# Unread bf16 products on TensorE in the last stage of a two-layer decoder

## The chip, the cores and the metric

The kernel runs on one core of a Trainium2 chip, as one program in one launch. The metric is the device time of that launch in microseconds (us). The core has a matrix engine (TensorE, PE in the rows), a vector engine (VectorE, DVE), an activation engine (ScalarE, ACT), GpSimd (POOL) and a sync engine (SyncE, SP) that issues most transfers. Each runs its own instructions in order and waits for the others on semaphores. TensorE writes into PSUM, which has eight banks of 512 floats a partition; VectorE and ScalarE read its results there. TensorE's clock is granted at one of two levels: 1.00 in the rows is 2.4 GHz, 0.50 is 1.2 GHz.

## What is computed

32 sequences of 64 rows of 128 floats pass two decoder layers, each of self attention, cross attention and a routed feed-forward part, with a layer norm behind each. Everything is float32. Cut to what matters:

```python
x = _layernorm(x + _L0_attn_ref(x, ...))
x = _layernorm(x + _L0_xattn_ref(x, ctx, ctx, ...))
x = _layernorm(x + _L0_ffn_ref(x, ...))          # 64 experts, the best 6 of a row, and a shared part
x = _layernorm(x + _L1_attn_ref(x, ...))         # self attention, one head
x = _layernorm(x + _L1_xattn_ref(x, ctx, ctx, ...))  # 16 heads of 8
x = _layernorm(x + _L1_ffn_ref(x, ...))

def _L1_ffn_ref(src, ...):      # a relative-position attention and 32 experts, the best 4 of a row
    x = _layernorm(src, ln1_g, ln1_b)
    ...
    att = softmax((ac + bd) * scale)
    src = src + einsum('bhij,bjhd->bihd', att, v) @ wo
    x2 = _layernorm(src, ln2_g, ln2_b)
    sel = sigmoid(x2 @ sel_w)
    ...                         # gate: the best 4 of sel
    h = relu(einsum('bsd,edh->bseh', x2, keys))
    return src + einsum('bseh,ehd,bse->bsd', h, values, gate)
```

## The kernel before

The 2048 rows are four groups of 512 (GROUPS), and a group is two streams of 256 rows (s is 0 or 1). The program has three stages. Stage A takes the first layer's two attentions and its routing, a group at a time. Stage B gathers the rows by expert and runs the 64 experts. Stage C, which begins at about 353 us, takes the rest: the norm behind the first layer, the second layer's self attention (S1), cross attention (X1) and relative attention (R1), the router's logits and the 32 experts of the second layer.

In stage C `pe_second` is one stream's program on TensorE, a generator that yields between its steps. `alternate` writes out the order: one step of stream 0, one step of something beside, one step of stream 1, one step beside, and so on. Group 0 runs by itself, with `pe_warm` beside: each step there is two unread products (`pe_fill(2)`, 128x512 in bf16 of `ones_b` and `warm_b` into bank 6). Then a loop of three passes runs group g + 1 with `pe_moe` of group g beside: one step is an expert's first product (line 544) and the previous expert's second (line 550); some steps are empty. Last come the experts of group 3 alone. The 32 experts of a group take fewer steps than a pass has, so from the softmax of the second half of R1 on nothing runs beside. VectorE and ScalarE have their programs in the same order of steps.

A step's data lie in four banks: `banks(s)` gives a, b, c, d = 3s, 3s + 1, 3s + 2, 6 + s. Banks 6 and 7 belong to the experts in the loop. In `pe_cross` (X1 and R1) the scores of half a stream go to a and a + 1 (`scores`, line 410), VectorE subtracts the maximum and ScalarE takes the exponential, then TensorE transposes the weights into the same banks (`turned`, line 419), multiplies them with the values into c (`weighed`, line 425), transposes the output into a (line 447) and projects it into b (line 452). VectorE adds the projection and takes the norm (`dve_ln`, lines 827 to 842, with a power on GpSimd), and `pe_xT` (line 319) transposes the normed rows into c for the next product. Line 521 computes the router's logits behind R1. Before group 0 TensorE waits for the second half of the gathered rows and issues `pe_fill(24)`.

Of the kernel before, what the change touches and what calls it, by code (L numbers as in the profile page):

```python
# [94 lines left out]
def decoder(nc, io):  # L95
    ctx = ExitStack()
    with ctx:
# [7 lines left out]
        def sem(name):  # L105
            if name not in sems:
                sems[name] = ctx.enter_context(nc.semaphore(name))
            return sems[name]
# [129 lines left out]
        def bank(k):  # L238
            return PS[:, k, :]

        def banks(s):

            return 3 * s, 3 * s + 1, 3 * s + 2, 6 + s

        def tiles(k, w=D):

            return PS[:, k, 0:ST * w].rearrange("p (t d) -> p t d", t=ST)

        def mine(s):

            return slice(ST * s, ST * s + ST), slice(SW * s, SW * s + SW)
# [11 lines left out]
        def rel_bank(a, m):  # L263

            return a + (0, 2, 1)[m % 3]
# [13 lines left out]
        X0, X1, R1 = Layer("x0", "cross"), Layer("x1", "cross"), Layer("r", "cross")  # L279
# [3 lines left out]
        def once(eng, name, u, s, per=1):  # L283

            eng.wait_ge(name, u * (STREAMS * per) + per * (s + 1))
# [11 lines left out]
        def use_self(g):  # L297
            return g + GROUPS
# [4 lines left out]
        def use_xT(g, i):  # L303
            return g * 4 + (2 * GROUPS + i)
# [10 lines left out]
        def pe_xT(pe, u_ready, s, src, use, bk):  # L315

            once(pe, *u_ready, s)
            for t in range(ST):
                last = nc.tensor.transpose(tiles(bk)[:, t, :], src[:, ST * s + t, :], ident)  # L319
            last.then_inc(sem("xT_mm"), 1)  # L320
# [35 lines left out]
        def read_out(pe, rel, s, m):  # L356

            t, r = m // 4, m % 4
            pe.wait_ge(sem("bd_ev_v" if r % 2 else "bd_ev_a"), rel * (2 * GT) + (2 * (STREAMS * t + s) + r // 2 + 1))

        def pe_cross(pe, L, u, s, rel=None):

            a, b, c, d = banks(s)
            tl, tk = mine(s)
            kv = xT[:, tk] if rel is not None else ctx2[:, SB * s:SB * s + SB, 0, :]
            mm(bank(b)[:, 0:SW], wm[L.key + "k"], kv, start=True, stop=True).then_inc(L("k_mm"), 1)  # L366
            mm(bank(a)[:, 0:SW], wm[L.key + "q"], xT[:, tk], start=True, stop=True).then_inc(L("q_mm"), 1)

            for i in range(SB):
                last = mm(PS[:, c, i * D:(i + 1) * D], ctx2[:, SB * s + i, :, :].rearrange("p j k -> p (j k)"),  # L370
                          wm[L.key + "v"], start=True, stop=True)
            last.then_inc(L("v_mm"), 1)
            yield
            yield
            once(pe, L("q_ready"), u, s)
            if rel is not None:

                once(pe, L("v_ready"), u, s, per=2)
                for t in range(ST):
                    for r in range(4):  # L380
                        m = 4 * t + r
                        if m >= 3:
                            read_out(pe, rel, s, m - 3)
                        if m == 2:
                            once(pe, L("ka_ready"), u, s)
                        if m == 0 or m >= 2:
                            pe.sem_inc(sem("passed"), 1)
                        rows = slice(64 * (r % 2), 64 * (r % 2) + 64)
                        for j in range(2):
                            last = mm(PS[64 * j:64 * j + 64, rel_bank(a, m), 0:4 * REL], qT[rows, seq_cols(s, t, j)],  # L390
                                      pexp[rows, 4 * (r // 2):4 * (r // 2) + 4, :], start=True, stop=True)
                        last.then_inc(sem("bd_mm"), 1)
                    yield
                for m in range(4 * ST - 3, 4 * ST):
                    read_out(pe, rel, s, m)
            once(pe, L("ka_ready"), u, s)
            pe.sem_inc(sem("passed"), 1)

            def weighed_from(t):

                if t:
                    tile(pe, L("o_ready"), u, t - 1, s)
                else:
                    once(pe, L("v_ready"), u, s, per=2)

            def scores(t):
                for j in range(2):
                    for f in range(HF):
                        rows = slice(64 * f, 64 * f + 64)
                        last = mm(PS[64 * j:64 * j + 64, a + f, :], qT[rows, seq_cols(s, t, j)],  # L410
                                  kexp[rows, s, :, 2 * t + j, :], start=True, stop=True)
                last.then_inc(L("s_mm"), 1)

            def turned(t):
                tile(pe, L("p_ready"), u, t, s)
                for half in range(2):
                    for n in range(4):
                        hp = 4 * half + n
                        last = nc.tensor.transpose(bank(a + half)[:, n * P:(n + 1) * P], ss[:, ST * s + t, hp * P:(hp + 1) * P], ident)  # L419
                    last.then_inc(L("pT_mm"), 1)  # L420

            def weighed(t):
                for hp in range(HP):
                    for j in range(2):
                        last = mm(PS[64 * j:64 * j + 64, c, hp * VW:(hp + 1) * VW], pT[:, s, hp, 64 * j:64 * j + 64],  # L425
                                  vexp[:, SB * s + 2 * t + j, hp, :], start=True, stop=True)
                last.then_inc(L("o_mm"), 1)

            for t in range(ST):
                if t:  # L430

                    tile(pe, L("pT_ready"), u, t - 1, s, per=2)
                    pe.sem_inc(sem("passed"), 1)
                scores(t)
                if t:
                    weighed_from(t - 1)
                    weighed(t - 1)
                yield
                turned(t)
                yield  # L440
            tile(pe, L("pT_ready"), u, ST - 1, s, per=2)
            weighed_from(ST - 1)
            weighed(ST - 1)
            yield
            tile(pe, L("o_ready"), u, ST - 1, s)
            for t in range(ST):
                last = nc.tensor.transpose(tiles(a)[:, t, :], o[:, ST * s + t, :], ident)
            last.then_inc(L("oT_mm"), 1)
            yield
            once(pe, L("oT_ready"), u, s)  # L450
            for t in range(ST):
                last = mm(tiles(b)[:, t, :], oT[:, SW * s + t * P:SW * s + (t + 1) * P], wm[L.key + "o"], start=True, stop=True)
            last.then_inc(L("proj_mm"), 1)
            yield

        def pe_first(pe, g, s):
# [43 lines left out]
        def pe_second(pe, g, s):  # L500
            a, b, c, d = banks(s)
            yield
            pe_xT(pe, (N1("ln_ready"), g), s, x, use_xT(g, 0), c)
            yield
            once(pe, sem("xT_ready"), use_xT(g, 0), s)
            yield from pe_self(pe, S1, use_self(g), s, xT)
            pe_xT(pe, (S1("ln_ready"), use_self(g)), s, x, use_xT(g, 1), c)
            yield
            once(pe, sem("xT_ready"), use_xT(g, 1), s)
            pe.wait_ge(sem("ctx_in"), g * 32 + (32 * GROUPS + 32))  # L510
            yield from pe_cross(pe, X1, use_cross(g, 0), s)
            pe_xT(pe, (X1("ln_ready"), use_cross(g, 0)), s, o, use_xT(g, 2), c)
            yield
            once(pe, sem("xT_ready"), use_xT(g, 2), s)
            once(pe, sem("ctx_self"), g, s, per=2)
            yield from pe_cross(pe, R1, use_cross(g, 1), s, rel=g)
            pe_xT(pe, (R1("ln_ready"), use_cross(g, 1)), s, o, use_xT(g, 3), c)
            yield
            once(pe, sem("xT_ready"), use_xT(g, 3), s)
            for t in range(ST):  # L520
                last = mm(tiles(a, E1)[:, t, :], xT2[:, SW * s + t * P:SW * s + (t + 1) * P], sel_w[:], start=True, stop=True)
            last.then_inc(F1("lg_mm"), 1)

        def pe_fill(n, bk=6):

# [32 lines left out]
        def _(pe):  # L558
# [13 lines left out]

            for n in range(len(NEAR)):
                pe.wait_ge(sem("near"), n + 1)
# [659 lines left out]
        def _(pool):  # L1234
# [8 lines left out]
            def scatter(g, first, last):  # L1243
                for i in range(first, last):
                    s, t, k = i // (ST * TOP0), i // TOP0, i % TOP0
                    if i == first or i % (ST * TOP0) == 0:
                        pool.wait_ge(R0("dest_ready"), STREAMS * g + s + 1)
                    G.indirect_dma_start(taken_rows, bass.IndirectOffsetOnAxis(dest[:, GT * g + t, k:k + 1], 0), tab[:, t, :], None,  # L1248
                                         bounds_check=SLOTS - 1, oob_is_err=False).then_inc(sem("scattered"), 16)
                    if g == GROUPS - 1 and i in NEAR:  # L1250
                        pool.sem_inc(sem("near"), 1)
# [36 lines left out]
WARM_TURNS = 38  # L1288
LATE_WARM_TURNS = 60
NEAR = 13, 18, 23  # L1290


def constants():
# [56 lines left out]
```

## Time and profile before

| | us |
|---|---|
| median of three runs | 1086.83 |
| lowest and highest of them | 1080.36, 1094.02 |
| the profiled execution | 1089.28 |
| its span, first to last instruction | 1087.5 |

The profile is of one execution. A row of its first part gives an engine's busy time, its share of the span and its number of instructions. The windows view gives the busy time of each engine in a stretch and the granted clock there. A row of the timeline is a run of like instructions of one engine: start, time from the first to the end of the last, engine, line and operation, what it writes and reads, how many; in brackets the idle time of the engine before it and what ended that. A float32 product stands as two records, so eight transposes of the program's 128x512 weights stand as x8. The chain of waits is followed back from the last instruction to what released each.

### The profile page before, as it was taken

How to read it: one execution, taken by the hardware profiler on the slowest of the kernel's cores; microseconds unless marked ns; L12 is line 12 of the kernel's file. 1: busy time of each engine (PE TensorE's matmuls, PEld its weight loads, DVE VectorE, ACT ScalarE, POOL GpSimd, SP SyncE). 2: the span in 40 equal slices, each digit the busy share in tenths (PEclk: the TensorE clock that was granted, in tenths of full speed). 3: DMA queues.
4: the chain of work that ended last, by engine and by line, in shares of the span. 5: the costliest groups of instructions: out<-in, count | busy, mean ns of one | idle time of the engine just before them, and what ended most of it. 6: DMA issues, size and time to landing. Idle time of an engine off the chain costs nothing.

```text
span 1087.5 us, 16710 instructions
## 1 busy us (share of the span) xinstructions
PE 809.4 (74%) x5848; PEld 535.5 (49%) x5892; DVE 622.6 (57%) x1896; ACT 373.3 (34%) x722; POOL 169.0 (16%) x196
## 2 busy tenths in 40 slices
PE   4877787877477476785786985679687678697897
PEld 3554554545166244253554554456435455444575
DVE  5565555655022355646566586656577657568566
ACT  2524333252024052521253632244442126353232
POOL 0027063260736201001001001000101000100100
PEclk9999999999789698966898995699897589899699
DMA  9401010000374500530000260000081000032000
GB/s 332 170 23 30 0 39 1 20 1 0 107 230 115 203 31 2 207 102 0 1 2 1 97 212 11 1 0 2 1 268 50 2 1 1 1 138 94 10 1 11
DMA packets 43167, 68.50 MB, mean 63 GB/s; under 512 B 24348, under 2 KB 33306, under 8 KB 41947
## 3 DMA queue, kind: packets, MB, share of 16 engines
q1 hardware_dynamic: 35355, 65.79, 18.5%
q0 software_dynamic: 5632, 0.77, 0.5%
q10 hardware_dynamic: 2112, 1.05, 0.3%
q8 instruction: 41, 0.67, 0.3%
q14 instruction: 27, 0.22, 0.1%
HBM read 39.56 MB, written 39.26 MB: 72 GB/s over the span
## 4 chain that ended last, share of the span: by engine, by line
PE 53%; DVE 26%; issue 8%; ACT 5%; POOL 4%; DMA 3%; DVEq 0%; SPq 0%; POOLq 0%; ACTq 0%
PE PS L550 10%; PE PS L544 9%; PE PS L527 7%; DVE mx L930 4%; DVE work L931 4%; PE PS L425 3%; DVE acc L1063 3%; PE PS L410 3%; DVE work L928 3%; PE PS L419 2%; PE PS L390 2%; POOL rstd L1241 2%; PE PS L319 2%; PE PS L370 2%; ACT work L669 2%
## 5 line engine op out<-in xcount | busy, mean ns | idle before, releaser
L1063 DVE SCALAR_TENSOR_TENSOR acc<-PS,gate,acc 128x128 f32<-128x128 f32 x512 | 143.9, 343 | 130.1 <-PE PS L550 130.0
L550 PEld LDWEIGHTS PS<-late,land 128*128 128x128 f32 x1024 | 144.4, 207 | 105.1 <-issue 104.2
L527 PE MATMUL PS<-warm_b,ones_b 128*128 128x512 bf16 x476 | 152.0, 419 | 27.7 <-DMA yrows<-made_rows 17.5
L550 PE MATMUL PS<-late,land 128*128 128x128 f32 x1024 | 147.8, 291 | 30.2 <-DVE acc L1063 30.2
L544 PE MATMUL PS<-xT,late 128*128 128x512 f32 x256 | 153.3, 685 | 18.8 <-ACT land L730 13.6
L1241 POOL TENSOR_TENSOR rstd<-ve,half 128x2 f32<-128x2 f32 x64 | 43.8, 701 | 794.7 <-DVE ve L832 794.7
L730 ACT ACTIVATE land<-PS 128x512 f32<-128x512 f32 x128 | 77.0, 602 | 127.9 <-PE PS L544 127.8
L1248 POOL DMA_INDIRECT taken_rows<-tab,dest x96 | 93.8, 978 | 91.8 <-DVE dest L1003 64.1
L669 ACT ACTIVATE work<-work 128x1024 f32<-128x1024 f32 x48 | 51.0, 1064 | 143.3 <-DVE work L931 143.3
L419 PE MATMUL PS<-cst,work 128*128 128x128 f32 x384 | 55.8, 292 | 38.7 <-ACT work L669 38.7
L625 ACT ACTIVATE xT<-PS 128x256 f32<-128x256 f32 x48 | 18.5, 385 | 192.0 <-PE PS L319 192.0
L527 PEld LDWEIGHTS PS<-warm_b,ones_b 128*128 128x128 bf16 x520 | 50.6, 106 | 62.7 <-issue 44.6
L419 PEld LDWEIGHTS PS<-cst,work 128*128 128x128 f32 x384 | 45.1, 149 | 51.7 <-ACT work L669 50.3
L425 PEld LDWEIGHTS PS<-vexp,work 128*64 128x64 f32 x1536 | 55.2, 154 | 28.1 <-issue 24.0
L544 PEld LDWEIGHTS PS<-xT,late 128*128 128x128 f32 x256 | 43.5, 212 | 41.8 <-ACT land L730 26.8
L410 PE MATMUL PS<-work,qT 64*64 64x512 f32 x384 | 55.5, 632 | 10.2 <-issue 10.1
L655 ACT ACTIVATE work<-PS,bkey,cst 128x256 f32<-128x256 f32 x128 | 59.6, 605 | 5.3 <-PE PS L366 5.3
L425 PE MATMUL PS<-vexp,work 128*64 128x18 f32 x1536 | 59.5, 224 | 0.0
L319 PE MATMUL PS<-cst,x 128*128 128x128 f32 x64 | 17.2, 361 | 53.6 <-DVE x L838 53.6
L930 DVE TENSOR_REDUCE mx<-PS 128x16 f32<-128x1024 f32 x32 | 39.1, 1222 | 23.6 <-PE PS L410 23.6
L676 ACT ACTIVATE work<-PS 128x512 f32<-128x512 f32 x96 | 50.2, 596 | 1.8 <-PE PS L419 1.7
L390 PE MATMUL PS<-pexp,qT 64*64 64x508 f32 x256 | 45.7, 602 | 6.5 <-ACT big L664 6.5
(176 smaller groups left out, 1086.6 us busy)
## 6 DMA issues: line engine op xcount, KB each, us to landing
relbuf<-big SPq DMA_DIRECT2D x16, 1016.0 KB, 4.6
work<-in_w SPq DMA_DIRECT2D x24, 352.0 KB, 5.0
big<-relbuf SPq DMA_DIRECT2D x32, 256.0 KB, 4.1
made_rows<-yrows SPq DMA_DIRECT2D x4, 1536.0 KB, 16.1
yrows<-made_rows SPq DMA_DIRECT2D x8, 768.0 KB, 7.1
ctx<-in_ctxT SPq DMA_DIRECT2D x16, 256.0 KB
late<-taken_rows SPq DMA_DIRECT2D x8, 402.0 KB, 6.9
taken_rows<-yrows SPq DMA_DIRECT2D x2, 1536.0 KB, 7.6
```

The costliest lines, as they stand in the source:

```text
L390: last = mm(PS[64 * j:64 * j + 64, rel_bank(a, m), 0:4 * REL], qT[rows, seq_cols(s, t, j)], pexp[rows, 4 * (r // 2):4 * (r // 2) + 4, :], ...
L410: last = mm(PS[64 * j:64 * j + 64, a + f, :], qT[rows, seq_cols(s, t, j)], kexp[rows, s, :, 2 * t + j, :], start=True, stop=True)
L419: last = nc.tensor.transpose(bank(a + half)[:, n * P:(n + 1) * P], ss[:, ST * s + t, hp * P:(hp + 1) * P], ident)
L425: last = mm(PS[64 * j:64 * j + 64, c, hp * VW:(hp + 1) * VW], pT[:, s, hp, 64 * j:64 * j + 64], vexp[:, SB * s + 2 * t + j, hp, :], start= ...
L527: mm(bank(bk), ones_b[:], warm_b[:], start=True, stop=True)
L544: mm(bank(hidden[e % n]), keys[:, e, :], xT2[:], start=True, stop=True).then_inc(F1("he_mm"), 1)
L550: last = mm(PS[:, output[(e - 1) % n], t * D:(t + 1) * D], he[:, (e - 1) % 2, t * P:(t + 1) * P], values[:, e - 1, :], start=True, stop=True)
L669: act(ss[:, ST * s + t, :], ss[:, ST * s + t, :], ACT.Exp, scale=HEAD_SCALE).then_inc(L("p_ready"), 1)
L730: act(he[:, e % 2, :], bank(hidden[e % n]), ACT.Relu).then_inc(F1("he_ready"), 1)
L930: ch(V.tensor_reduce(m, sp, AX.X, ALU.max))
L1063: last = V.scalar_tensor_tensor(acc[:, t, :], PS[:, output[(e - 1) % n], t * D:(t + 1) * D], gate[:, t, e - 1:e], acc[:, t, :], ALU.mult, ...
L1248: G.indirect_dma_start(taken_rows, bass.IndirectOffsetOnAxis(dest[:, GT * g + t, k:k + 1], 0), tab[:, t, :], None, bounds_check=SLOTS - 1, ...
```

## The change

`pe_fill(n, bank)` is issued at seven more places of stage C, once each in each of the four groups. The products are those of `pe_warm`, 128x512 in bf16, they signal nothing, and nobody reads them. Each writes a bank of the stream's own (or, at one place, of stream 0's) whose content has been read by then. Four places lie at the end of a step, in front of whatever runs beside: 24 products behind the second stream's projection of X1, 14 behind that of R1, 8 behind the second stream's first scores of R1, 8 behind the second stream's logits. Two lie ahead of the first stream's `pe_xT`: 16 ahead of the transposes of the first norm, 8 ahead of those behind S1. One, of 10, lies ahead of the second stream's `turned` of the second half of R1, behind a new wait for the first stream's first output, which has the bank that they write.

```diff
@@ pe_cross
                 if t:
                     weighed_from(t - 1)
                     weighed(t - 1)
+                if rel is not None and s and not t:
+                    pe_fill(WARM_SCORES, c)
                 yield
+                if rel is not None and s and t:
+                    tile(pe, L("o_ready"), u, 0, 0)
+                    pe_fill(WARM_SOFTMAX, banks(0)[2])
                 turned(t)
                 yield
...
             last.then_inc(L("proj_mm"), 1)
+            if s and L is not X0:
+                pe_fill(WARM_RELATIVE if rel is not None else WARM_CROSS, a)
             yield
@@ pe_second
             yield
+            if not s:
+                pe_fill(WARM_NORM, b)
             pe_xT(pe, (N1("ln_ready"), g), s, x, use_xT(g, 0), c)
             yield
             once(pe, sem("xT_ready"), use_xT(g, 0), s)
             yield from pe_self(pe, S1, use_self(g), s, xT)
+            if not s:
+                pe_fill(WARM_SELF, a)
             pe_xT(pe, (S1("ln_ready"), use_self(g)), s, x, use_xT(g, 1), c)
...
             last.then_inc(F1("lg_mm"), 1)
+            if s:
+                pe_fill(WARM_ROUTE, b)
@@
+WARM_CROSS, WARM_RELATIVE, WARM_ROUTE, WARM_NORM, WARM_SELF = 24, 14, 8, 16, 8
+WARM_SCORES, WARM_SOFTMAX = 8, 10
```

## Rows read from the trace of the kernel before

**Rows 1.** The page, part 1: TensorE's busy time, share and instructions.

```profile
PE 809.4 (74%) x5848; PEld 535.5 (49%) x5892; DVE 622.6 (57%) x1896; ACT 373.3 (34%) x722; POOL 169.0 (16%) x196
```

**Rows 2.** Windows view: busy us (count) of each engine, granted clock, DMA share.

```profile
677.90:852.00 174.10, 131.32 (x904) 88.62 (x904) 112.99 (x326) 62.62 (x120) 8.19 (x12) 0.83 0.16 51
...
830.70:868.00 37.30, 23.05 (x126) 16.64 (x127) 22.96 (x89) 6.51 (x16) 4.09 (x6) 0.50 0.03 8
...
888.70:892.00 3.30, 3.23 (x9) 2.15 (x10) 1.65 (x7) 0.98 (x2) 0.05 (x1) 0.50 0.01 2
...
939.90:949.90 10.00, 3.29 (x13) 3.06 (x14) 6.89 (x29) 0.78 (x3) 1.52 (x3) 0.50 0.00 1
...
984.20:987.40 3.20, 2.89 (x7) 1.85 (x8) 3.13 (x3) 0.26 (x1) 0.00 (x0) 0.50 0.71 178
```

**Rows 3.** Timeline of TensorE in group 0: start, us, engine, line, what.

```profile
376.51 0.38 PE L319 MATMUL PS<-cst,x 128*128 128x128 f32 x2
...
397.11 1.46 PE L527 MATMUL PS<-warm_b,ones_b 128*128 128x512 bf16 x6
...
415.20 1.09 PE L419 MATMUL PS<-cst,work 128*128 128x128 f32 x8 [1.16 <-ACT work L669]
...
431.21 1.06 PE L527 MATMUL PS<-warm_b,ones_b 128*128 128x512 bf16 x2
...
466.10 1.97 PE L419 MATMUL PS<-cst,work 128*128 128x128 f32 x8 [1.63 <-ACT work L669]
...
481.25 1.09 PE L419 MATMUL PS<-cst,work 128*128 128x128 f32 x8 [2.77 <-ACT work L669]
...
498.11 0.69 PE L319 MATMUL PS<-cst,o 128*128 128x128 f32 x2 [4.40 <-DVE o L842]
```

**Rows 4.** Timeline of VectorE in group 0.

```profile
373.83 1.28 DVE L838 TENSOR_SCALAR x<-x,mv,rstd 128x128 f32<-128x128 f32 x4 [0.69 <-POOL rstd L1241]
...
422.55 0.42 DVE L1027 TENSOR_TENSOR x<-PS,x 128x256 f32<-128x256 f32 x1 [0.45 <-PE PS L452]
...
493.31 0.42 DVE L1038 TENSOR_TENSOR src<-PS,x 128x256 f32<-128x256 f32 x1 [0.86 <-PE PS L452]
```

**Rows 5.** Timeline of TensorE, end of the second pass and the third.

```profile
810.38 2.07 PE L544 MATMUL PS<-xT,late 128*128 128x512 f32 x2 [3.19 <-ACT land L730]
...
830.55 1.95 PE L419 MATMUL PS<-cst,work 128*128 128x128 f32 x8 [3.87 <-ACT work L669]
...
832.43 3.61 PE L425 MATMUL PS<-vexp,work 128*64 128x18 f32 x64
...
835.97 1.45 PE L447 MATMUL PS<-cst,o 128*128 128x128 f32 x4
...
837.21 2.00 PE L452 MATMUL PS<-W,oT 128*128 128x128 f32 x8
...
844.04 1.36 PE L319 MATMUL PS<-cst,o 128*128 128x128 f32 x4 [4.83 <-DVE o L842]
...
845.20 1.91 PE L521 MATMUL PS<-sel_w,xT 128*128 128x32 f32 x8
...
849.54 2.07 PE L544 MATMUL PS<-xT,late 128*128 128x512 f32 x2 [2.43 <-issue]
...
862.33 1.36 PE L319 MATMUL PS<-cst,x 128*128 128x128 f32 x4 [6.24 <-DVE x L838]
...
888.77 0.69 PE L319 MATMUL PS<-cst,x 128*128 128x128 f32 x2 [3.15 <-DVE x L838]
...
946.61 2.05 PE L550 MATMUL PS<-late,land 128*128 128x128 f32 x8 [8.83 <-DVE acc L1063]
```

**Rows 6.** Timeline of VectorE at the end of the relative attention.

```profile
836.09 0.26 DVE L914 RECIPROCAL rs<-PS 128x16 f32<-128x16 f32 x1 [1.10 <-PE PS L425]
```

**Rows 7.** The chain of waits behind the first norm: start, us, what.

```profile
863.69 1.71 PE PS L544 x2
...
868.55 0.86 PE PS L544 x2
```

## The prediction, made before the changed kernel ran

> **What bounds the kernel now.** I read the busy times first, then the windows view for the last stage, then the timeline of TensorE (PE) there, and the timelines of VectorE (DVE) and the chain of waits to see whose delay counts. PE is busy 74% of the span and carries more than any other engine [rows 1]. In stage C (from 352.7 us) a pass of the loop takes 174.1 us, PE is busy for 131.3 of it and DVE for 113.0, at a mean granted clock of 0.83 [rows 2]. So PE has 43 us of waits in a pass, and part of its work runs at the lower of its two levels (0.50, which is 1.2 GHz; 1.00 is 2.4 GHz). The three passes run the same instructions; the stretch from 830 to 988 us stands for them.
>
> The reader is to see two things in the timeline of PE. First, the waits: 3.15 us before the transposes at 888.77, 3.19 before 810.38, 3.87 before 830.55, 4.83 before 844.04, 2.43 before 849.54, 6.24 before 862.33, 8.83 before 946.61 [rows 5]. Each ends with DVE or ScalarE (ACT), bar the loop's branch at 849.54. Second, what comes behind them: 0.50 from 888.7 to 892.0, from 939.9 to 949.9, from 984.2 to 987.4, and, longest, from 830.7 to 868.0 without a break [rows 2]. A wait of 1.16 us (before 415.20) leaves the products behind it fast: eight transposes take 1.09 us there; the same eight behind waits of 3.87 us, or of 1.63 us after an earlier fall, take 1.95 and 1.97 [rows 3, 5]. So long waits cost twice: themselves, and slow products behind them wherever PE is what the others wait for.
>
> **The change, part by part.** Nothing is removed or moved. Per group of 512 rows it adds 24 + 14 + 8 + 16 + 8 + 8 + 10 = 88 products of 128x512 bf16, 352 in four groups, each with its weight load on PE's own queue; no DMA, no other engine's instruction. One wait is added on PE (o_ready of stream 0 ahead of WARM_SOFTMAX); the transposes queued behind it need a later result of the same DVE sequence, so it costs nothing by itself. What a fill costs: six take 1.46 us at 397.11, of which the overlap of the last is some 0.17, so 0.216 each at the high level; the pair at 431.21, at the low level, lasts 1.06 us and so 0.43 each [rows 3]. PE takes its products in order, so a burst is free as long as it is shorter than the wait that it is put into.
>
> Bursts at the high level, beside their waits [rows 5]: SELF 8 x 0.216 = 1.73 in 3.15 us, 1.42 left; SOFTMAX 2.16 in 3.87, 1.71 left; RELATIVE 3.02 in 4.83, 1.81 left; ROUTE 1.73 in 2.43; NORM 3.46 in 6.24, 2.78 left; CROSS 5.18 in 8.83, 3.65 left (one expert's first product runs between, as before). SCORES 1.73 in 3.19, before 810.38. All fit, so the products themselves are costed at nothing in the three passes; their cover is these waits for DVE and ACT. What is left decides whether the clock is held. No row shows a wait between 1.16 us (held) and 2.77 us, before 481.25 (lost) [rows 3]; bounds are all held and none. I take up to 1.81 as held, nearer to the first, and 2.78 and 3.65 as lost.
>
> What a held clock gives, per pass:
> SELF: 888.7 to 892.0 is 3.3 us at 0.50 with PE busy 3.23 of them [rows 2], half of it 1.6.
> SOFTMAX: at 834 DVE is still busy with the norm of the expert sum; it then waits only 1.10 us for the second stream's PV product [rows 6]. So of the four low-clock blocks from 830.55 (1.95, 3.61, 1.45 and 2.00 us) not half of all 9 us comes back, but these 1.10, half of the second stream's transpose (0.35) and of its projection (0.45): 1.9.
> RELATIVE: the transposes at 844.04 and the router's logits at 845.20 last 1.36 and 1.91 us [rows 5]; DVE waits for both; with ACT's copy between them I take half of the first (0.6) and of the second stream's logits (0.4): 1.0.
> SCORES: from 984.2 to 987.4 DVE is busy for 3.13 of 3.20 us [rows 2]; PE isn't what is late there: 0.
> NORM: the low level behind 862.33 lasts until 868.0, 5.7 us, and there PE is the path: one expert's first product takes 1.71 us where the next takes 0.86 [rows 7]. The fill delays the fall but leaves 2.78 us; I take 3.3 us at the low level, as behind 888.77, instead of 5.7: half the difference, 1.2 (bounds 0 and 2.85).
> CROSS: behind 946.61 it is 3.3 us already [rows 2, 5]: 0 (bounds 0 and 1.65).
> Sum 5.7 a pass, 17.1 in three. The faster products of expert 0 and 1 ahead of NORM are not counted: DVE's norm ends 6.24 us after them either way.
>
> Group 0 runs without experts, with fills in pairs between the steps.
> SOFTMAX there: the same chain, from the second stream's transposes to DVE's read of its projection, takes 422.55 - 415.20 = 7.35 us in the cross attention (high) and 493.31 - 481.25 = 12.06 in the relative one (low) [rows 3, 4]: 4.7.
> RELATIVE, behind 498.11: 1.0 as in a pass and 0.43 for each of three pairs of fills in line: 2.3.
> SELF 1.6 as in a pass.
> SCORES: behind 466.10 eight transposes at 1.97 against 1.09, a pair of fills and the scores at the same ratio would give 2.2; but a faster PE waits longer before 466.10 (1.63 plus about 1.3), which may lose the clock again; I take a quarter, 0.6.
> NORM in group 0 has no cover: DVE's norm ends at 373.83 + 1.28 = 375.11, and the fills that are there already hold the transposes until 376.51 [rows 3, 4]. All 16 stand in front: 3.5 us lost.
> Together 5.7. At the end of the stage ROUTE stands before the last experts: 1.7 us against two first products that are slow now; taken as 0.
>
> Sum: 17.1 + 5.7 = 22.8 us. The profiled execution took 1089.3 us (span 1087.5 and 1.8 around it), which gives 1066. The runs' median is 1086.8, 2.5 lower, and one execution lies where its waits happen to fall; I leave 1066 as it is.
>
> **A rule against it.** From 830.55 to 839.2 PE works without a wait, and the clock stays at 0.50 [rows 2, 5]; two of the four blocks are transposes. The Trainium skill, TensorE: Matmul & The Clock Gate, Part 4: PE-mode transpose, says that a transpose does not count towards the raised clock as other products do. By the rows, then, SOFTMAX has to hold the clock over work that can't raise it; by that rule the transposes would be as good as a wait, and the clock would be lost behind the burst.
>
> **The rivals.**
> 1. The clock falls again behind SOFTMAX, among the transposes. For it: the 8.7 us just named. Against it: behind 415.20 the same blocks, with two fills between each, stay fast. The passes lose 1.9 + 1.0 each, and RELATIVE's 14 fills at 0.427 are 5.98 us in a wait of 4.83, 1.15 late: 22.8 - 8.7 - 3.5 = 10.6, which is 1079.
> 2. Everything is held: NORM 2.85 and CROSS 1.65 in full (1.65 + 1.65 more a pass, 9.9) and in group 0 SCORES in full and, from the slow fills at 431.21, some 2 us behind CROSS [rows 3]: 22.8 + 9.9 + 3.6 = 36, 1053. Against it: 3.65 us of wait left behind CROSS.
> 3. Slower: the bursts themselves run at the low level and end after what they wait beside. At 0.427 CROSS is 10.25 us in 8.83, SELF 3.42 in 3.15, SOFTMAX 4.27 in 3.87, RELATIVE 5.98 in 4.83, ROUTE 3.42 in 2.43, NORM 6.83 in 6.24: 1.4 + 0.3 + 0.4 + 1.15 + 1.0 + 0.6 = 4.9 a pass, 14.6 in three; group 0 adds 3.5 (NORM), 1.5 and 1.6: 21 in all, 1110 at most, if no clock is won. It decides where a mean fill is above about 0.4 us; against it, the existing bursts turn fast (376.51 follows one at the high level). Half of it with part of the gains is 1090 to 1100.
>
> **How the numbers follow.** Forecast 0.53, rival 1 0.20, rival 2 0.17, rival 3 0.10. A 2% change, about what a measurement of this kernel can tell from none, is 21.7 us, a median of 1065; the forecast's own range, 1058 to 1075, straddles it, so just over half of its chance counts as faster: 0.17 + 0.29 = 0.46. Slower by over 2% is the far end of rival 3, 0.04; the rest, 0.50, is within 2%. The range takes in rivals 1 and 2 and leaves out rival 3 and a little at both ends: 1051 to 1082.
>
> **What would show it.** In the changed profile: 352 more products at line 527's place with a mean well below 0.419 us in stage C; in a pass a clock of 1.00 from the second transposes of the relative attention to the router's logits, and behind the transposes of the norm between self and cross attention; the transposes at 376.5 in group 0 about 3.5 us later against the stage's start; a pass of some 168 us instead of 174. The prediction is wrong if 0.50 stands behind the bursts of SOFTMAX and SELF, if the waits for DVE vanish while the pass stays as long (bursts too long), or if CROSS and NORM hold the clock to the end of their waits.

## The result, and the profile after

The changed kernel takes 1078.86 us (median, 1073.31 to 1082.42) against 1088.93 for the kernel before, timed beside it: a ratio of 0.9906, interval 0.9885 to 0.9926, or 10.1 us less. Forecast was 22.8 us. The profiled execution took 1079.14 us, its span 1077.3.

The page of the changed kernel: busy times, the granted clock in 40 slices, the group of all fills.

```profile
PE 859.2 (80%) x6244; PEld 546.9 (51%) x6244; DVE 623.0 (58%) x1896; ACT 372.4 (35%) x722; POOL 169.1 (16%) x196
...
PEclk9999989999879699999899998899998889999898
...
L540 PE MATMUL PS<-warm_b,ones_b 128*128 128x512 bf16 x872 | 239.9, 402 | 24.7 <-DMA yrows<-made_rows 17.2
```

TensorE (PE) is busy 49.8 us more than in [rows 1] (where some 44 products have no record: 5848 products stand beside 5892 weight loads), the other engines as before: the fills were added, and they went into what was idle.

I cut stage C at the starts of the transposes behind the first norm (line 319), which open group 0 and each pass. From the windows view of the kernel before, the three stretches from there on are 172.2, 174.6 and 225.2 us (the last runs to the end of the span), at a granted clock of 0.85, 0.83 and 0.89; group 0 takes 139.0. The windows view of the changed kernel, with the columns of [rows 2]: group 0, a stretch of pass 1 in which the clock is low, then the passes.

```profile
375.30:508.40 133.10, 109.84 (x832) 58.66 (x830) 77.33 (x186) 47.65 (x91) 7.95 (x12) 1.00 0.26 93
...
651.80:658.60 6.80, 6.69 (x72) 5.56 (x69) 3.67 (x18) 1.26 (x4) 1.36 (x2) 0.50 0.13 41
...
508.60:680.30 171.70, 144.38 (x992) 91.95 (x992) 112.99 (x326) 62.74 (x120) 8.17 (x12) 0.93 0.16 51
680.30:851.50 171.20, 142.66 (x993) 89.88 (x993) 112.94 (x326) 62.73 (x120) 8.19 (x13) 0.94 0.17 52
851.50:1077.30 225.80, 196.45 (x1284) 131.48 (x1284) 143.67 (x452) 80.64 (x150) 8.18 (x12) 0.92 0.10 31
```

In group 0 the clock stays at 1.00, and the group, from its first transposes at 382.02 to 508.6, takes 126.6 us instead of 139.0. In passes 1 and 2 the clock rises from 0.85 and 0.83 to 0.93 and 0.94, and they are still 171.7 and 171.2 us long; the last stretch is 0.6 longer. From the start of pass 1 to the end it is 568.7 against 572.0 us. So group 0 gave 12.4 us, less the 3.8 by which its transposes start later (12.15 us behind the first fill, at 369.87, instead of 8.32 us, the first fill of before being at 368.19), and the passes gave 3.3 where 17.1 was forecast. That is 11.9; what lies ahead of the first fill, which the change does not touch, was 1.7 us longer in this execution, and the spans differ by 10.2.

The timeline of TensorE in the changed kernel, columns as in [rows 3]: group 0 up to 468.35, then places of the passes. SELF, SOFTMAX and the other names are those of the constants in the change; each stands for its burst.

```profile
369.87 12.32 PE L540 MATMUL PS<-warm_b,ones_b 128*128 128x512 bf16 x44 [17.23 <-DMA yrows<-made_rows]
382.02 0.38 PE L319 MATMUL PS<-cst,x 128*128 128x128 f32 x2
...
468.35 1.09 PE L419 MATMUL PS<-cst,work 128*128 128x128 f32 x8 [2.79 <-ACT work L682]
...
533.98 0.44 PE L319 MATMUL PS<-cst,x 128*128 128x128 f32 x2 [1.43 <-DVE x L851]
...
535.78 2.05 PE L563 MATMUL PS<-late,land 128*128 128x128 f32 x8 [0.50 <-DVE acc L1076]
...
592.15 1.13 PE L563 MATMUL PS<-late,land 128*128 128x128 f32 x8 [3.66 <-DVE acc L1076]
...
633.47 1.09 PE L419 MATMUL PS<-cst,work 128*128 128x128 f32 x8 [1.97 <-ACT work L682]
...
646.37 2.32 PE L540 MATMUL PS<-warm_b,ones_b 128*128 128x512 bf16 x10
650.40 1.09 PE L419 MATMUL PS<-cst,work 128*128 128x128 f32 x8 [1.71 <-ACT work L682]
651.42 3.36 PE L425 MATMUL PS<-vexp,work 128*64 128x18 f32 x64
654.89 1.26 PE L452 MATMUL PS<-cst,o 128*128 128x128 f32 x4
656.05 2.07 PE L457 MATMUL PS<-W,oT 128*128 128x128 f32 x8
...
680.33 1.36 PE L319 MATMUL PS<-cst,x 128*128 128x128 f32 x4 [4.27 <-DVE x L851]
...
763.59 1.31 PE L563 MATMUL PS<-late,land 128*128 128x128 f32 x8 [3.65 <-DVE acc L1076]
...
765.54 1.91 PE L557 MATMUL PS<-xT,late 128*128 128x512 f32 x2
...
821.64 1.09 PE L419 MATMUL PS<-cst,work 128*128 128x128 f32 x8 [1.71 <-ACT work L682]
822.67 2.05 PE L425 MATMUL PS<-vexp,work 128*64 128x18 f32 x64
826.14 1.18 PE L452 MATMUL PS<-cst,o 128*128 128x128 f32 x4 [1.42 <-DVE o L928]
```

The bursts fit: 1.43 is left behind SELF (533.98), 1.71 behind SOFTMAX (650.40), as worked out ahead. But behind the one the expert's eight products at 535.78 take 2.05 us, where 1.13 is the time at the high level (592.15); behind the other the transposes are still fast, and then the weighed products take 3.36 us and the projection 2.07, where 2.05 and 1.20 are to be had (the profile of `hold`, below). In pass 2 it goes otherwise: behind the same 1.43 us at SELF the eight products take 1.13 (708.38), and behind the same 1.71 at SOFTMAX the weighed products take 2.05 (822.67); there the clock falls at the next wait, 1.42 us before 826.14. Behind NORM 4.27 us are left and the clock is low: its four transposes last 1.36 us, as long as before. The second stream's transposes behind SCORES (633.47) run into a wait of 1.97 us for ScalarE that was 0.35 to 0.46 before.

### The profile page after: what moved, and what is told of

It reads as the page before. It is cut to its first block, busy times and chain, and to the rows that moved or that the text cites. A ratio compares the mean times of both kernels' runs of the same rounds, so it can differ in the third digit from the quotient of the medians.

```text
span 1077.3 us, 17458 instructions
## 1 busy us (share of the span) xinstructions
PE 859.2 (80%) x6244; PEld 546.9 (51%) x6244; DVE 623.0 (58%) x1896; ACT 372.4 (35%) x722; POOL 169.1 (16%) x196
## 4 chain that ended last, share of the span: by engine, by line
PE 52%; DVE 27%; issue 8%; ACT 6%; POOL 5%; DMA 2%; DVEq 0%; SPq 0%; POOLq 0%; ACTq 0%
PE PS L563 10%; PE PS L557 8%; PE PS L540 8%; DVE mx L943 4%; DVE work L944 4%; DVE acc L1076 3%; PE PS L410 3%; POOL rstd L1254 3%; DVE work L941 3%; PE PS L390 2%; DVE stats L840 2%; PE PS L605 2%; PE PS L425 2%; PE PS L419 2%; PE PS L370 2%
## 5 line engine op out<-in xcount | busy, mean ns | idle before, releaser
L540 PE MATMUL PS<-warm_b,ones_b 128*128 128x512 bf16 x872 | 239.9, 402 | 24.7 <-DMA yrows<-made_rows 17.2
L563 PEld LDWEIGHTS PS<-late,land 128*128 128x128 f32 x1024 | 139.9, 201 | 87.6 <-issue 86.7
L563 PE MATMUL PS<-late,land 128*128 128x128 f32 x1024 | 144.4, 287 | 15.8 <-DVE acc L1076 15.7
L557 PE MATMUL PS<-xT,late 128*128 128x512 f32 x256 | 144.2, 648 | 10.1 <-ACT land L743 8.1
L540 PEld LDWEIGHTS PS<-warm_b,ones_b 128*128 128x128 bf16 x872 | 85.2, 103 | 106.7 <-issue 55.0
L419 PE MATMUL PS<-cst,work 128*128 128x128 f32 x384 | 51.8, 278 | 34.9 <-ACT work L682 34.9
L419 PEld LDWEIGHTS PS<-cst,work 128*128 128x128 f32 x384 | 41.8, 141 | 48.8 <-ACT work L682 47.5
L425 PEld LDWEIGHTS PS<-vexp,work 128*64 128x64 f32 x1536 | 50.8, 144 | 25.6 <-issue 22.2
L425 PE MATMUL PS<-vexp,work 128*64 128x18 f32 x1536 | 55.0, 217 | 0.0
```

Source lines behind the costliest of these rows:

```text
L540: mm(bank(bk), ones_b[:], warm_b[:], start=True, stop=True)
L557: mm(bank(hidden[e % n]), keys[:, e, :], xT2[:], start=True, stop=True).then_inc(F1("he_mm"), 1)
L563: last = mm(PS[:, output[(e - 1) % n], t * D:(t + 1) * D], he[:, (e - 1) % 2, t * P:(t + 1) * P], values[:, e - 1, :], start=True, stop=True)
```

## The experiments

Two theories stood beside mine. Mine (P): the passes stay long because the clock is still lost in what the bursts leave of the waits; hold it there, and they get shorter. The first rival (R): VectorE and ScalarE set the pace of a pass, and the clock there is worth little. The second (Q): the bursts themselves stand in front of work, and less of them would be faster. Every kernel below is the changed kernel with an edit, timed beside the kernel before, whose median lay between 1088.15 and 1091.47 us; so kernels are compared by their ratios.

The results of all, with the stretches cut as above in each one's profile, which is of one execution (that of `hold` took 1055.20 us, the lowest of its six):

| kernel | median us | ratio to before (interval) | group 0 | passes 1, 2 | from pass 1 to the end |
|---|---|---|---|---|---|
| before | | 1 | 139.0 | 172.2, 174.6 | 572.0 |
| changed | 1078.86 | 0.9906 (0.9885 to 0.9926) | 126.6 | 171.7, 171.2 | 568.7 |
| group0_only | 1081.94 | 0.9922 (0.9890 to 0.9954) | 126.5 | 176.4, 172.1 | 576.4 |
| passes_only | 1085.40 | 0.9965 (0.9935 to 0.9995) | 139.0 | 169.7, 173.9 | 565.5 |
| no_norm0 | 1075.87 | 0.9867 (0.9838 to 0.9895) | 126.6 | 172.0, 174.0 | 572.1 |
| hold | 1061.35 | 0.9721 (0.9690 to 0.9753) | 126.6 | 166.1, 167.7 | 549.3 |
| hold_tail | 1074.82 | 0.9865 (0.9825 to 0.9906) | 126.6 | 170.7, 170.6 | 562.5 |
| hold_norms | 1069.72 | 0.9835 (0.9796 to 0.9874) | 126.6 | 171.7, 170.6 | 561.1 |
| hold_self | 1069.20 | 0.9827 (0.9786 to 0.9868) | 126.5 | 169.1, 169.6 | 562.1 |
| hold_no_norm0 | 1054.66 | 0.9694 (0.9656 to 0.9732) | 126.7 | 166.1, 167.8 | 549.4 |
| soft14 | 1074.77 | 0.9884 (0.9848 to 0.9920) | 126.6 | 171.4, 171.4 | 568.5 |
| no_softmax | 1075.92 | 0.9897 (0.9858 to 0.9936) | 126.7 | 171.6, 174.0 | 571.9 |
| no_scores | 1078.51 | 0.9917 (0.9881 to 0.9952) | 126.7 | 171.6, 171.2 | 566.1 |

**Where the gain lies.** `group0_only` keeps the bursts in group 0 alone, `passes_only` in the passes alone (u and g are integers in group 0, registers of the loop in a pass). The edit of the first, made at all seven places; the second has `not isinstance(u, int)`:

```diff
-                pe_fill(WARM_NORM, b)
+                burst(g, WARM_NORM, b)
...
+        def burst(u, n, bk):
+            if isinstance(u, int):
+                pe_fill(n, bk)
```

> The seven bursts in group 0 alone, none in the three passes. In the changed trace group 0 ends 8.8 us earlier against the start of its norm, although its first burst costs 3.65. Three theories on the passes: (P) the clock isn't held there, the low stretches only move; (R) the clock is held well enough, but VectorE and ScalarE set the end there; (Q) the bursts win time there and stand in the way for as much. All three give this kernel 8 to 10 us less than before, 1079 to 1081, as fast as the changed kernel within 3 us. The forecast on record (5.7 here, 17.1 in the passes) gives 5.7, 1083, and 4 us more than the changed kernel.

> The bursts in the three passes alone, none in group 0. The changed trace puts 4.2 us on the passes: 1083 to 1087 by P, R and Q. The forecast on record gives 17.1 less than before: 1072.

Group 0 alone brings 8.5 us (0.0078 of the kernel before, 1091.5 beside it), the passes alone 3.8, and the interval of the passes reaches almost to nothing. The profiles say the same: group 0 is 126.5 us with its bursts and 139.0 without. From pass 1 to the end, two kernels without a burst there, before and `group0_only`, took 572.0 and 576.4, and three with the same bursts there, the changed kernel, `no_norm0` and `passes_only`, 568.7, 572.1 and 565.5. So the 3.3 us between before and changed are no more than what such passes vary by; by the means of these five profiles the bursts won some 5 us there, by the ratios 1.7 (changed against `group0_only`) to 3.8 (`passes_only`). The forecast, 17.1, failed in the passes.

**NORM in group 0.** `no_norm0` leaves out those 16 products:

```diff
-            if not s:
+            if not s and not isinstance(g, int):
                 pe_fill(WARM_NORM, b)
```

> The changed kernel without the 16 products ahead of the first norm's transposes in group 0 (they stay in the passes). By the row of before those transposes follow a burst without a wait, so all 16 are late: 3.5 us faster than the changed kernel, 1075. If the wait there were longer in most runs than in the profiled one: no change.

The timeline of TensorE in `no_norm0`:

```profile
369.89 8.45 PE L540 MATMUL PS<-warm_b,ones_b 128*128 128x512 bf16 x27 [17.52 <-DMA yrows<-made_rows]
378.18 0.38 PE L319 MATMUL PS<-cst,x 128*128 128x128 f32 x2
```

The transposes follow the first fill by 8.29 us here and by 12.15 in the changed kernel: 3.9 us, in line with the 3.5 priced. The ratio is lower by 0.0039, or 4.2 us, though the two intervals overlap a little. Group 0 itself is 126.6 long either way, so these products buy nothing.

**Can the clock be held in the passes?** `hold` leaves group 0 as it is and sizes the bursts of the passes to what was left of the waits, with three small bursts at places that had none: PD (8, ahead of the first stream's transposes of pd in S1, where TensorE waits 2.25 us for VectorE), SC2 (8, ahead of the second stream's first `turned` in R1) and OT (6, ahead of stream 0's output transposes in R1). As NORM below, RELATIVE goes from 14 to 18, CROSS from 24 to 36, SELF from 8 to 12, in the passes alone:

```diff
+            if L.key == "s1" and not s and not isinstance(u, int):
+                pe_fill(8, b)
             once(pe, L("pd_ready"), u, s, per=2)
...
-                    pe_fill(WARM_SOFTMAX, banks(0)[2])
+                    pe_fill(WARM_SOFTMAX if isinstance(u, int) else 14, banks(0)[2])
+                if rel is not None and s and not t and not isinstance(u, int):
+                    pe_fill(8, c)
                 turned(t)
...
+            if rel is not None and not s and not isinstance(u, int):
+                pe_fill(6, a)
             tile(pe, L("o_ready"), u, ST - 1, s)
...
-                pe_fill(WARM_NORM, b)
+                pe_fill(WARM_NORM if isinstance(g, int) else 32, b)
```

> Group 0 as in the changed kernel; in the passes more bursts, sized to the waits that the changed trace shows at the high level: 14 in place of 10 ahead of the second stream's last transposes, 6 ahead of the first stream's output transposes, 8 ahead of the second stream's first transposes, 8 ahead of the self attention's transposes, 12 for 8, 18 for 14, 36 for 24, 32 for 16. P: the granted clock is 1.00 nearly through the passes and each gets some 6 us shorter: 1061. R: the clock is 1.00 and the time stays within 4 us of the changed kernel, 1075 to 1079. Q: more bursts, more in the way: 1083 or more.

1061.35 us. The windows view of `hold`, its three stretches:

```profile
504.10:670.20 166.10, 148.64 (x1047) 91.27 (x1054) 112.78 (x326) 62.69 (x120) 8.18 (x12) 0.99 0.16 53
670.20:837.90 167.70, 150.22 (x1046) 92.99 (x1055) 113.40 (x329) 62.70 (x120) 8.21 (x13) 0.98 0.16 53
837.90:1053.40 215.50, 193.20 (x1324) 126.90 (x1329) 142.72 (x450) 80.51 (x150) 8.20 (x12) 0.99 0.10 33
```

The timeline of TensorE in `hold`, the same tail of pass 1 as above from 646.37 on (of the 14, 6 and 32 products of its bursts one each has no record):

```profile
636.77 2.97 PE L546 MATMUL PS<-warm_b,ones_b 128*128 128x512 bf16 x13
640.59 1.09 PE L421 MATMUL PS<-cst,work 128*128 128x128 f32 x8 [0.85 <-ACT work L688]
641.61 2.05 PE L427 MATMUL PS<-vexp,work 128*64 128x18 f32 x64
643.82 1.24 PE L546 MATMUL PS<-warm_b,ones_b 128*128 128x512 bf16 x5 [0.16 <-issue]
645.08 0.93 PE L458 MATMUL PS<-cst,o 128*128 128x128 f32 x4
645.99 1.20 PE L463 MATMUL PS<-W,oT 128*128 128x128 f32 x8
...
652.29 0.44 PE L319 MATMUL PS<-cst,o 128*128 128x128 f32 x2 [1.21 <-DVE o L861]
...
661.62 6.85 PE L546 MATMUL PS<-warm_b,ones_b 128*128 128x512 bf16 x31
670.23 0.44 PE L319 MATMUL PS<-cst,x 128*128 128x128 f32 x2 [1.75 <-DVE x L857]
```

With 62 more products a pass than the changed kernel, it is 19.4 us shorter from pass 1 to the end, and by the ratios 0.0185, or 20.2 us, faster. Q falls, and so does R for the pass as a whole: VectorE does the same 113 us of work in a pass of 166.1 as in one of 174.6. The weighed products take 2.05 us instead of 3.36, the projection 1.20 instead of 2.07. P holds. In `hold` too the clock is not at 1.00 throughout: behind NORM the expert's product at 671.39 takes 1.92 us.

**Which part of it?** Three kernels do a third of `hold` each: `hold_tail` SOFTMAX 14, OT 6 and RELATIVE 18; `hold_norms` NORM 32 and CROSS 36; `hold_self` SELF 12, PD 8 and SC2 8.

> Of the bursts that the held kernel adds in the passes, those at the end of the relative attention alone: 14 for 10 ahead of the second stream's last transposes, 6 ahead of the first stream's output transposes, 18 for 14 behind the projection. Theory P, additive: the three places of the held kernel's 17.5 us give about 5, 5 and 7, this one 5: 1074. Rival T: the end of the relative attention is where the clock is lost, and whatever follows in the pass starts low because of it: this part alone gives 12 or more, 1067 or less. Rival S: VectorE sets the end there (it waited only 1.10 us for TensorE), so next to nothing: 1077 to 1079.

> Of the held kernel's additions, the two long bursts beside norms alone: 32 for 16 ahead of the first norm's transposes, 36 for 24 behind the cross attention's projection, in the passes. The changed trace has 5 to 7 us at the low level behind the first norm in each pass and 3.4 behind the second in one of three. P: 5 in all, 1074. T: less than 3, since the burst starts at the low level and ends late. If a burst at the low level overruns the norm (32 x 0.427 = 13.7 us): slower than 1079.

> Of the held kernel's additions, the three short ones alone: 8 ahead of the self attention's transposes, 12 for 8 ahead of the next transposes, 8 ahead of the second stream's first transposes of the relative attention. In the changed trace the clock is low there for 3.4 to 6.8 us at one or two of these places in each pass, each worth 1.2 to 1.7 us. P: 7 in all, 1072. T: 3 or less.

From pass 1 to the end they save 6.2, 7.6 and 6.6 us against the changed kernel, 20.4 together where `hold` saves 19.4; by the ratios it is 0.0041, 0.0071 and 0.0079, together 0.0191 against 0.0185. So the three add up, as far as single profiles and intervals of 0.004 to either side can tell, and no one of them is the key. In a pass they are worth some 2.1, 2.5 and 2.2 us.

**The tail, one burst at a time.** `soft14` has SOFTMAX at 14 in the passes and no more; `no_softmax` has neither the burst nor its wait there; `no_scores` has no SCORES there. The edit of `no_softmax` (that of `no_scores` is the same with `not t`, that of `soft14` stands in `hold`):

```diff
-                if rel is not None and s and t:
+                if rel is not None and s and t and isinstance(u, int):
```

> The changed kernel with 14 products for 10 ahead of the second stream's last transposes, in the passes alone: 0.85 us of the wait is left instead of 1.71. If the length of what is left decides: the clock is 1.00 through those transposes and the products behind, and 1 to 1.5 us a pass comes back (as in the kernel with the three additions at that place): 1075. If the transposes and narrow products behind the burst lose the clock whatever stands before them: 0.50 behind it, 1079.

> The changed kernel without the 10 products and their wait ahead of the second stream's last transposes, in the passes alone. The forecast on record priced this burst at 1.9 us a pass and needed it for 1.0 more behind the projection: 6 to 9 us slower than the changed kernel, 1085 to 1088. If it doesn't hold the clock, as the changed trace has it in all three passes: within 2 us of the changed kernel.

> The changed kernel without the 8 products behind the second stream's first scores, in the passes alone. The forecast priced them at 0, as VectorE sets the pace there; the changed trace shows 1.5 us won and given back in a longer wait for ScalarE (1.97 us), with a low stretch behind it in two of three passes, 1.6 us each. Within 2 us of the changed kernel by the forecast; 2 to 4 us faster if the longer wait loses the clock in most runs.

The timeline of TensorE in `no_softmax`, the same tail of pass 1:

```profile
650.40 1.09 PE L419 MATMUL PS<-cst,work 128*128 128x128 f32 x8 [3.87 <-ACT work L682]
651.43 3.42 PE L425 MATMUL PS<-vexp,work 128*64 128x18 f32 x64
654.89 1.32 PE L452 MATMUL PS<-cst,o 128*128 128x128 f32 x4
656.06 2.07 PE L457 MATMUL PS<-W,oT 128*128 128x128 f32 x8
```

and in `soft14`:

```profile
645.83 1.09 PE L419 MATMUL PS<-cst,work 128*128 128x128 f32 x8 [0.85 <-ACT work L682]
646.85 2.05 PE L425 MATMUL PS<-vexp,work 128*64 128x18 f32 x64
650.32 1.18 PE L452 MATMUL PS<-cst,o 128*128 128x128 f32 x4 [1.43 <-DVE o L928]
651.29 2.08 PE L457 MATMUL PS<-W,oT 128*128 128x128 f32 x8
```

Without the burst the wait is 3.87 us instead of 1.71, and behind it the rows are the same to 0.06 us: ten products there were as good as none. With fourteen, 0.85 us are left and the weighed products are fast; then TensorE is early and waits 1.43 us for VectorE's output (line 928), and the projection is slow again. From the transposes to those of the next norm, `soft14` takes 658.21 - 645.83 = 12.38 us, changed 12.57, and `hold`, whose six products of OT stand in that new wait, 11.70. Up to the output transposes it is 4.49 us in all four kernels, whether the weighed products are slow or fast: here VectorE sets the pace, as R has it, and what `hold` gains in the tail lies behind, from the output transposes to those of the next norm (7.21 us, changed 8.08). The times of `soft14`, `no_softmax` and `no_scores` all lie inside the changed kernel's interval or overlap it: each burst alone is worth nothing that can be told here, SCORES too.

**The best of them.** `hold_no_norm0` is `hold` without NORM in group 0.

> The held kernel without the 16 products ahead of the first norm's transposes in group 0, which took 3.0 us off the changed kernel. Added up: 1058. If the clock of group 0 needs them: 1061 or more.

1054.66 us, a ratio of 0.9694 (0.9656 to 0.9732): 33 us below the kernel before, and by the ratios 0.0212, some 23 us, below the changed one.

## Why the prediction was wrong, point by point

- **The step that failed** is "I take up to 1.81 as held". SELF (1.43 left) and SOFTMAX (1.71) were each followed by 0.50 in two of three passes. In the other, SELF held it; behind SOFTMAX it was lost one wait later. `no_softmax` shows that in the tail the burst made no difference. This is the place that rival 1 names, and its 1079 is the time measured; but it loses only the tail, while here SELF and NORM were lost as well, RELATIVE's part came, and group 0 gave more than forecast, so the agreement is partly chance.
- **What that step stood on**, that no row shows a wait between 1.16 and 2.77 us, does not hold in the trace of the kernel before. The transposes of pd in S1 wait 2.25 us in every pass; in pass 1 the clock was kept, in passes 2 and 3 lost (530.73, 703.84, and 878.21 with 1.92 us for the product at 879.84):

```profile
530.73 0.44 PE L346 MATMUL PS<-cst,pd 128*128 128x128 f32 x2 [2.25 <-DVE pd L868]
...
532.16 1.02 PE L544 MATMUL PS<-xT,late 128*128 128x512 f32 x2
...
703.84 0.44 PE L346 MATMUL PS<-cst,pd 128*128 128x128 f32 x2 [2.25 <-DVE pd L868]
...
705.48 1.91 PE L544 MATMUL PS<-xT,late 128*128 128x512 f32 x2
```

- **A place that the sum left out** is this same wait. In the changed kernel, which has no burst there, the clock was lost behind it in all three passes: from the transposes of pd to those behind S1 it takes 10.79, 10.50 and 11.78 us, where the kernel before took 9.39, 10.70 and 10.56, and `hold`, with PD, 9.38 or 9.39. That is 2.4 us given back in three passes.
- **The prices of a held clock** were right in kind. `hold` gets (572.0 - 549.3) / 3 = 7.6 us a pass where 5.7 were forecast, but it also keeps most of the clock behind NORM and CROSS, which in full would make the forecast 9.0, and fills three places that the forecast had not. So no run shows the 5.7 by itself. What was wrong is whether these bursts hold it: they got 1.1.
- **NORM, 1.2 a pass**: 0.4 to 0.6 from its transposes to those of pd (14.63, 15.75 and 15.51 us, before 15.21, 16.14 and 15.88), less than kernels without it differ by (15.21 and 16.12 in pass 1 of before and `group0_only`). Its 16 products leave 4.27 us, not 2.78: the products ahead of them are faster now (1.12 us at 670.58, before 2.07) and end sooner, and VectorE's norm does not come earlier by as much. That the norm ends "6.24 us after them either way" was the error; the same effect was named for SCORES in group 0. NORM 32 with CROSS 36 gave 2.5 a pass.
- **CROSS, 0**: 3.66 us were left and taken as lost; in passes 1 and 3 the clock was kept, in pass 2 (763.59) lost. In group 0, with 2.62 left, it was kept.
- **SCORES, 0 a pass**: no gain, as forecast. With the burst the second stream's transposes wait 1.97 us for ScalarE, without it 0.33 (`no_scores`, pass 1), and in both they start 9.14 us behind the second stream's first scores. What was not foreseen is that the longer wait lost the clock in passes 1 and 3: from the transposes at 630.46 to those at 644.54 it takes 14.08 us there, in pass 2 12.47. By its ratio `no_scores` is no faster all the same.
- **RELATIVE, 1.0 a pass**: 0.7 and 1.0 together with ROUTE, from the router's transposes to those of the next norm (17.36 and 17.29 us, before 18.09 and 18.29). It does not hang on SOFTMAX: `no_softmax` has 17.41 and 17.47. The 14 products run partly at the low level, 3.52 us in pass 1 and 4.92 in pass 2.
- **Group 0**: 8.6 us net against 5.7. NORM's loss is 3.8 (3.5 forecast), SELF 1.6 (1.6), SOFTMAX 4.7 (4.7) less 0.6 of longer wait ahead of it, RELATIVE with ROUTE 2.3 (2.3), CROSS and SCORES together 4.4 (0.6), because no clock was lost there.
- **ROUTE and the end, 0**: the last stretch is 0.6 longer, 0.4 of it in pass 3 ahead of the router's transposes. **Rival 2** (all held, 1053) is what `hold` comes near to, with larger bursts and three more. **Rival 3** (slower) did not come: slow bursts are seen, and what pass 3 is longer by is small.
- **The rule on transposes** (the Trainium skill, TensorE: Matmul & The Clock Gate, Part 4: PE-mode transpose: they do not count for the raised clock as other products do) agrees with where the clock fell in pass 1, behind eight transposes at 651.4. It does not settle the cause: in pass 2 the same transposes behind the same 1.71 us of wait are followed by fast products (822.67), and in `hold` they follow 0.85 us of wait and the clock stays. No run replaced a transpose by another product.

## What to carry to other kernels

Size fills by what they leave of the wait, and price a part of a wait filled at nothing until a row shows that it holds the clock: here ten products in 3.87 us were worth nothing, and bursts at ten places that left at most 1.8 us each gained 7.6 us a pass. Before a limit is read between two waits, look at every wait of the trace, and at the same wait in each pass: the 2.25 us of pd were held once and lost twice. Once one wait is held, work the timeline on to the next: the faster products end sooner, and the next wait grows (0.4 to 1.97; 4.27 where 2.78 was worked out) or appears (1.43 behind `soft14`). Leave fills out wherever the data is there already: 16 in front of ready transposes cost 3.9 us.

## What the runs showed of the hardware

The length of a wait alone does not say whether the clock is lost: 3.66 us at 592.15 were followed by products at the high level and 3.65 at 763.59, the same place one pass later, by the low one; 2.79 us at 468.35 were held, 1.71 at 650.40 were not. Even the same wait of the same length goes both ways: 1.43, 1.71 and 2.25 us each did, from pass to pass. What decides between them stays open. How far a stretch repeats itself differs: group 0 takes 126.5 to 126.7 us in every profile with its bursts, and passes 1 and 2 take 166.1 and 167.7 in one profile of a held kernel, 166.1 and 167.8 in the other, where the first pass of two kernels with no burst in the passes took 172.2 and 176.4. A held clock is not needed for it, though: group 0 without bursts took 139.0 us in both profiles that have it.
